# Graph attention stage: gather buffers released by halves, row addresses made at the start of a step, values before the next keys

**Profile.** The page is one execution under the profiler, slowest core; times in us unless marked ns, Lnnn a source line. Parts: engine busy times, 40 slices in busy tenths (PEclk is TensorE's granted clock), DMA queues, the critical chain, the costliest instruction groups (busy, mean ns, idle before and its releaser), DMA issues. The chain is left out here.

```text
span 3186.3 us, 44680 instructions
## 1 busy us (share of the span) xinstructions
PE 2211.9 (69%) x9541; PEld 1656.8 (52%) x9542; DVE 2310.6 (73%) x3525; ACT 1681.9 (53%) x5072; POOL 1771.6 (56%) x1909
## 2 busy tenths in 40 slices
PE   1799999999999999488424444444454444444798
PEld 0677777777777777333113333333333333333576
DVE  4788888888888888545447777777677777767455
ACT  0777777777777777222123334344343434333466
POOL 4566676667666676300355656666566666656211
PEclk7899999999999999689757777777767776776799
DMA  4322222222222222388455555555555555555100
GB/s 151 110 81 81 80 81 81 81 81 81 81 81 81 81 81 80 70 229 237 146 171 155 164 152 162 164 162 160 158 161 161 162 163 162 159 156 162 31 13 15
DMA packets 161859, 388.09 MB, mean 122 GB/s; under 512 B 49554, under 2 KB 64530, under 8 KB 161586
## 3 DMA queue, kind: packets, MB, share of 16 engines
q0 software_dynamic: 105040, 318.92, 35.0%
q1 hardware_dynamic: 56530, 57.59, 6.6%
q10 hardware_dynamic: 272, 11.42, 1.0%
HBM read 362.49 MB, written 36.72 MB: 125 GB/s over the span
## 5 line engine op out<-in xcount | busy, mean ns | idle before, releaser
L1443 PE MATMUL ps_sum<-kv_e,ident 128*128 128x264 f32 x1536 | 582.9, 559 | 765.5 <-DVE kv_e L1496 507.8
L404 POOL DMA_INDIRECT feat<-in_x_rows,idx x732 | 808.7, 1105 | 258.7 <-issue 257.3
L1443 PEld LDWEIGHTS ps_sum<-kv_e,ident 128*128 128x128 f32 x1536 | 435.0, 291 | 913.5 <-issue 723.0
L1328 POOL DMA_INDIRECT kv_e<-kv_rows,edge x768 | 727.5, 947 | 323.4 <-issue 282.0
L436 ACT ACTIVATE vsh<-feat,rec_a 128x256 f32<-128x256 f32 x2172 | 884.3, 494 | 25.1 <-DMA feat<-in_x_rows,idx 25.1
L480 PE MATMUL ps_a<-msg,hot 128*128 128x257 f32 x1440 | 448.7, 393 | 0.0
L482 PE MATMUL ps_a<-msg,hot 128*128 128x256 f32 x1440 | 428.3, 379 | 0.0
L1464 DVE TENSOR_TENSOR kv_e<-kv_e,ps_query 128x2048 f32<-128x2048 f32 x96 | 219.6, 2287 | 254.1 <-DMA kv_e<-kv_rows,edge 254.1
L484 PE MATMUL ps_a<-msg,hot 128*128 128x192 f32 x1440 | 351.2, 325 | 0.0
L482 PEld LDWEIGHTS ps_a<-msg,hot 128*128 128x128 f32 x1440 | 272.6, 189 | 39.9
L484 PEld LDWEIGHTS ps_a<-msg,hot 128*128 128x128 f32 x1440 | 273.1, 190 | 38.3
(11 more groups left out here) (328 smaller groups left out, 3127.3 us busy)
## 6 DMA issues: line engine op xcount, KB each, us to landing
ef<-in_ef_t SPq DMA_DIRECT2D x84, 256.0 KB
kv_e<-kv_rows,edge POOLq DMA_INDIRECT x768
feat<-in_x_rows,idx POOLq DMA_INDIRECT x732
rows_e<-in_ef_t ACTq DMA_DIRECT2D x1, 11152.0 KB, 41.0
rows_e<-rows SPq DMA_DIRECT2D x41, 272.0 KB, 3.4
kv_rows<-kv SPq DMA_DIRECT2D x20, 256.0 KB, 2.7
emb<-in_emb_t SPq DMA_DIRECT2D x182, 16.0 KB
xw<-in_x_rows SPq DMA_DIRECT2D x22, 128.0 KB
```

The lines of the kernel that those rows point to most:

```text
L404: pool.indirect_dma_start(out=feat[:, u, c, 0, :, :].rearrange("p a b -> p (a b)"), out_offset=None, in_=g.x_rows, in_offset=bass.Indirect ...
L1328: pool.indirect_dma_start(out=kv[:, u, s, :], out_offset=None, in_=g.kv_rows, in_offset=bass.IndirectOffsetOnAxis(ap=edge[:, u, s, DH + 1: ...
L1443: mm = pe.matmul(out, g.ident[:], kv[:, u, s, D - HEADS:], start=(s == 0), stop=False, skip_group_check=True)
```

**Starting point.**

| what | value |
|---|---|
| median of three runs | 3188.34 us (3183.98 to 3192.02) |
| the profiled execution's own time | 3188.06 us |
| its span in the profile | 3186.3 us |
| mean granted TensorE clock | 0.839 |
| first to last start of a key and value row gather | 1604.7 to 2939.8 us |
| VectorE busy, whole span | 2310.6 us (73%) |
| ScalarE busy, whole span | 1681.9 us (53%) |
| GpSimd busy, whole span | 1771.6 us (56%) |
| 2200 to 2300 us: PE, DVE, ACT, POOL busy | 48.81, 72.31, 41.96, 60.19 us |
| 2200 to 2300 us: DMA share, rate | 0.55, 158 GB/s |

**Task.**

```python
q = (xn @ Wq + bq).reshape(n, H, DH)          # H = 8 heads of DH = 32
k = (xn @ Wk + bk).reshape(n, H, DH)
v = (xn @ Wv + bv).reshape(n, H, DH)
ep = ef @ We + be
scores = jnp.einsum('ehd,ehd->eh', q[dst], k[src] + ep[:, None, :]) * scale
scores = scores * ew[:, None]
m = jax.ops.segment_max(scores, dst, num_segments=n)
ex = jnp.exp(scores - m[dst])
s = jax.ops.segment_sum(ex, dst, num_segments=n)
attn = ex / s[dst]
out = jax.ops.segment_sum(attn[:, :, None] * v[src], dst, num_segments=n)
```

**Patch.** GpSimd: the count `v_used` now rises twice per step; the first four gathers of a step wait for the first half of the buffer, the other four, after the edge gather, for the second. ScalarE: the addresses for step k + 3 are made first in step k, before the wait for the scores, no more after the query. TensorE waits for each half of the values and releases each half. VectorE: the values of step k come before the keys of step k + 1 and are scaled by two instructions of four slots; the product of the kept denominator and the fade moves into the next step, between the multiply and the reduce, save at the end of a lap of three.

```diff
+        HALF = SLOTS // 2
...
         def _(pool):
-            pool.sem_inc(v_used, RING)
+            pool.sem_inc(v_used, 2 * RING)
...
-                    pool.wait_ge(v_used, k + 1)
+                    pool.wait_ge(v_used, k * 2 + 1)
...
                             edges((u + 1) % RING)
+                            pool.wait_ge(v_used, k * 2 + 2)
+                            pool.sem_inc(g.asked, 1)
...
             def step(k, t, u, ahead):
 
+                point(k + RING, u)
                 act.wait_ge(v_arg, k + 1)
...
                     query(k + 2, (u + 2) % RING)
-                point(k + RING, u)
                 keep(k, (u - 1) % RING)
...
-                    pe.wait_ge(v_msg, k + 1)
                     out = ps_o[:, u, 0:HEADS + D]
-                    for s in range(SLOTS):
-                        mm = pe.matmul(out, g.ident[:], kv[:, u, s, D - HEADS:], start=(s == 0), stop=False,
-                                       skip_group_check=True)
-                    mm.then_inc(v_used, 1)
+                    for half in range(2):
+                        pe.wait_ge(v_msg, k * 2 + half + 1)
+                        for s in range(half * HALF, (half + 1) * HALF):
+                            mm = pe.matmul(out, g.ident[:], kv[:, u, s, D - HEADS:], start=(s == 0), stop=False,
+                                           skip_group_check=True)
+                        mm.then_inc(v_used, 1)
...
-            def scores(k, u):
+            def scores(k, u, before):
...
                                   ALU.mult).then_inc(v_mul, 1)
+                if before is not None:
+                    rescaled(k - 1, before)
...
             def values(k, u):
 
-                w = window_of(dve, k + 1)
-                vals = kv[:, u, :, D:].rearrange("p s (h d) -> p s h d", h=HEADS)
...
-                dve.tensor_tensor(vals, vals, by.broadcast_to([P, SLOTS, HEADS, DH]), ALU.mult).then_inc(v_msg, 1)
+                for half in range(2):
+                    slots = slice(half * HALF, (half + 1) * HALF)
+                    vals = kv[:, u, slots, D:].rearrange("p s (h d) -> p s h d", h=HEADS)
+                    dve.tensor_tensor(vals, vals, by[:, slots].broadcast_to([P, HALF, HEADS, DH]),
+                                      ALU.mult).then_inc(v_msg, 1)
+
+            def rescaled(k, u):
+
+                w = window_of(dve, k + 1)
                 dve.wait_ge(v_fade, k + 1)
                 dve.wait_ge(v_acc, k + 3)
                 dve.tensor_tensor(kept[:, u, 0:HEADS], g.acc[:, bass.ds(w, 1), 0:HEADS].rearrange("p a h -> p (a h)"),
...
                     k = t * RING + u
-                    scores(k, u)
+                    scores(k, u, u - 1 if u else None)
+                    values(k, u)
                     keys(k + 1, t + (u + 1) // RING, (u + 1) % RING)
-                    values(k, u)
+                    if u == RING - 1:
+                        rescaled(k, u)
```

**Outcome.** The edit hardly moved the run time (+0.39%).

| kernel | median | runs | ratio to before |
|---|---|---|---|
| before | 3185.28 us | 42 | |
| changed | 3199.45 us | 42 | 1.0039, 95% interval 1.0028 to 1.0051 |

The changed kernel is slower by 0.4%. Its profiled execution has a span of 3195.3 us at a mean granted TensorE clock of 0.841 (3186.3 us and 0.839 before). Row gathers start from 1602.9 to 2948.2 us; from the first gather of the first step to the first of the last, a step takes 14.03 us, before 13.94 us. The attention stage didn't get shorter.

A forecast was written before the change was run, and what follows sets the result against it. GpSimd's gathers were taken to bound the attention stage: removing 2.6 us of waiting from 13.9 us a step would save 250 us. With part coming back, about 12.0 us a step, a saving near 180 us, gave 3005 us (2935 to 3110).

The forecast's parts named there:

- 1.9 us a step saved out of 13.9: Attention stage: of 2.6 us waiting a step, about 1.9 us would go, near 180 us over 96 steps.
- the ring of buffers would have slack: Attention steps: with halves released and values ahead of keys, the ring of three buffers would no longer hold GpSimd's gathers.
- GpSimd's 11.25 us: GpSimd's attention step: nine gathers of 0.95 us with 0.30 us between, 9 x 1.25 us, claimed as the floor.
- early addresses would end their wait: GpSimd's wait for ScalarE's addresses, 169.9 us or 1.8 us a step, should go, addresses being ready most of a step sooner.
- release by halves would halve the wait behind TensorE's sums: Buffer release in the attention stage: the wait behind TensorE's sums, 6.1 us a step, would be halved.
- VectorE's step of 10.9 us with the exponential exposed: VectorE's attention step: four passes of 2.29 us, 1.1 us small operations, about 0.5 us exponential, close beneath GpSimd's floor.
- the denominator's stop would leave VectorE's path: VectorE's attention step: the denominator's stop of 1.94 us would no longer lie on its path.
- The named way to the other side: GpSimd's 2.67 us stop is the gathers' own queue: 14.2 us a step, 3215 us; slower overall was given 0.05.

**Why the prediction was wrong.**

The prediction was 3005 us (2935 to 3110), by 1.9 us a step saved out of 13.9. Measured was 3199.45 us, 0.4% slower.

**The main cause.** VectorE's wait for the gathers did shrink, from 254.1 to 24.3 us, and other engines took the gain, ScalarE's sequencer above all. While GpSimd's gathers run without pause, many of ScalarE's register, load and semaphore operations take about 0.7 us instead of 0.02 to 0.3 us. The kernel before had 145 such slow operations in the stage, 102 us in all, the changed one 442, 312 us in all. VectorE now waits for ScalarE (147.5 and 224.3 us). The runs that show it: with four row gathers a step instead of eight, no operation is slow and the changed kernel takes 2861.12 us, 10.5 us a step; the kernel before, cut likewise, takes 3005.47 us. So with half the gathers, where nothing is slowed, the change is worth 144 us, 4.8%. And with all eight gathers but seven activations fewer on ScalarE, the changed kernel's ratio to the kernel before falls from 1.0039 to 0.9913 (3130.12 us), some 40 us, though VectorE's and GpSimd's work is untouched. How the rest of the missing gain divides between ScalarE and TensorE's late releases (below) was not tested.

**Point by point.**

- That the ring of buffers would have slack, the addresses come in time, and GpSimd's 11.25 us be the floor: the step that failed. It priced each engine by its busy time at a fixed speed, and ScalarE, 53% busy over the span, wasn't in the sum at all. GpSimd still waits (359.5 + 184.2 us idle ahead of its gathers, less 0.3 us for each of 865) / 96 = 3.0 us a step, where it waited 2.9 us before by the same count.
- That early addresses would end their wait: it fell from 169.9 to 109.1 us, and all idle time ahead of the edge gathers from 210.8 to 184.2 us only, since ScalarE itself is late: its exponentials start 122 us in all after the scores are ready, against 12 us before. Alone they gave 0.7% (ratio 0.9928) and raised the slow operations from 145 to 299.
- That release by halves would halve the wait behind TensorE's sums: it grew. GpSimd's stops ahead of a step's first row gather went from 84.4 to 118.6 us. All 34 of the changed kernel end at a release by TensorE, recorded 4.1 us (median) after the modelled end of its matmuls (1.1 us before, 0.01 us in the runs with four gathers), and 31 times both halves come free within 0.5 us. Why they come late is open. Early addresses with halves, without the rest of the change, measured 1.0109 of the kernel before. The halves let the gathers of one step follow those of the last (42 runs of twelve or more, against 10 with early addresses alone), and VectorE then stops 294.6 us ahead of the denominator.
- VectorE's step of 10.9 us with the exponential exposed (its terms, 9.16 + 1.1 + 0.5, add up to 10.8): right within 4%, 10.5 us with four gathers. Its waits for the gathers shrank from 254.1 to 24.3 us, also as said; but all its larger waits together went from 388 to 396 us.
- That the denominator's stop would leave VectorE's path: it held only where ScalarE wasn't slow (14.0 us in all with four gathers against 176.5 us in the kernel before with four). With eight it grew from 126.0 to 224.3 us. Moving it was still right: with it the ratio went from 1.0109 to 1.0024.
- The named way to the other side, a stop that belongs to the gathers' own queue and meets GpSimd in every step, had the end nearly right, 14.2 us forecast and 14.03 measured, and the mechanism wrong. In the changed kernel every such stop ends with the release of the buffer. In the kernel before, the stop of 2.67 us at 2010.4 us was the buffer's too: GpSimd's wait is recorded until 2009.65 us, and `v_used` rose at 2009.61. Nor do bytes bound the stage: rows of 1 KB instead of 2 KB moved neither kernel by more than 0.6%. It is the gathers' effect on other engines.

The hint was in the trace of before. One activation on ScalarE, with no semaphore ahead of it, waited 136.7 us over the stage, up to 4.7 us at a time, while the same kind of instruction elsewhere followed after 0.3 us. It stands just ahead of the addresses, so those stops made part of the wait for them, and moving the addresses didn't cure their cause. Only part: with four gathers the kernel before waited 388.7 us for addresses without one slow operation.

**What stays open.** Why gathers slow ScalarE's sequencer and leave VectorE's alone, and why TensorE's releases come late in the same stage, is not shown. The Trainium skill, page "Runtime: NRT & Kernel Launch", section "Instruction fetch mechanics", tells of stalls where a taken branch leaves the part of the program that the engine holds. That doesn't fit here: the slow operations stand at changing places of ScalarE's loop and follow the gathers, and with four gathers the same loop has none. Between 1750 and 2900 us the trace of the changed kernel has packets on the gathers' queue alone, none on a queue of instructions. The Trainium skill, page "SBUF — State Buffer", section "Who interferes with whom", says that "DMA never contends with a compute engine". For the bytes moved the runs agree (DMA share 0.56 or 0.29, the same time). The section is about the ports of the memory; it says nothing of an engine's sequencer, and that is where the gathers cost here: they take ScalarE's register operations from 46 ns to some 700. The four-gather runs change the number of gathers in a step and the length of their runs together, and the attempt to space eight gathers moved them by 0.03 us only, so these two are not told apart.

**What to carry to other kernels.**

Before a wait is attacked, ask why the engine at its other end is late: an activation that follows 2 to 5 us after the last with no semaphore ahead of it was a sign of a slow sequencer here, and a change that keeps GpSimd's gathers busier can make that worse. Where indirect gathers run back to back, count ScalarE's register operations and loads as work, at some 0.7 us each, and leave out what can be left out: seven activations fewer gave some 40 us. Moving them to an engine that isn't slowed was not tried. Before a buffer is released in parts, look in the trace when the releases really come. The number of gathers counted for more than their size: half the bytes gave nothing, and half the gathers, a cut that leaves half the rows out, took the kernel before from 3157.12 to 3005.47 us and the changed one to 2861.12 us.

**What the hardware showed that was not expected.**

- ScalarE's sequencer works at about 0.7 us an operation in spells that mostly begin after the fifth gather of an unbroken run and, where the run has ended, mostly last 1.3 to 3.7 us beyond the start of its last gather. From the tenth gather of a run on, 123 of 159 operations were slow in the changed kernel. VectorE's loads in the same stage took 0.30 us throughout, and none of TensorE's and GpSimd's register operations was slow.
- TensorE's semaphores rise late in the same stage. In the changed kernel 85 of 123 recorded rises of `v_used` came more than 0.5 us after the modelled end of the matmul, before 19 of 62, and with four gathers 1 of 185. Those of VectorE and ScalarE came 0.01 us after the end in all of these kernels, but for one here and there. The ends of matmuls are modelled, so whether the matmuls run longer or the rise itself is held up is open.
- The effect does not depend on the bytes of a gather (436 slow operations with 1 KB rows, 442 with 2 KB), and the profiled execution is no exception: its 3197.04 us lie near the median of all 42, 3199.45 us.
- It seems to regulate itself: a slow ScalarE holds GpSimd back, the gathers pause, and ScalarE recovers. Of the eight kernels with all gathers and ScalarE's full work, the two of the comparison among them, seven lie between 13.88 and 14.14 us a step, whatever was reordered; only early addresses alone (13.58 us) fall below. (Chips differ by up to 0.3 us a step.) That the one drives the other is read from the order in the traces, not tested by itself.
